# Dynamic convolution: VectorE's choice of experts behind the moments, ScalarE in another order, VectorE adds the first image

## The diff under test

In the first step VectorE adds the two expert outputs of image 0 itself, and GpSimd begins with image 1 once the scales of image 0 are there. VectorE's choice of experts (`choose`) is no longer ahead of the moments but interleaved with the scales behind them; the subtraction for image i+1 stands behind that, and the places of the rows behind the subtraction. TensorE's `positions` moves from behind tap 1 to behind taps 3 and 4, and the logits now also wait for the running sum. ScalarE normalises image i+1 in step i behind the copy of the convolution, where before it normalised image i+2 at the end of the step, and the exponential moves behind the copy of the transposed image.

```diff
             def c_step(i):
                 nxt = i + 1
                 if isinstance(i.b, int) and i.b == -1:
-                    for k in range(3):
+                    pool_e.wait_ge(sem("C_stats"), 1)
+                    for k in range(1, 3):
                         sum_rows(Img(k // 2, k % 2))
...
                 if some(i.b):
                     pe.wait_ge(sem("C_lg_read"), i.b)
+                    apart(pe)
+                    pe.wait_ge(sem("C_msum"), i.b)
...
                 if live(i, IMAGES):
                     taps(i, (1,))
-                if live(older, IMAGES):
-                    positions("C_", older)
...
                 if live(i, IMAGES):
                     taps(i, (3, 4))
+                if live(older, IMAGES):
+                    positions("C_", older)
...
             def c_step(i):
                 older, old, nxt = i + (-2), i + (-1), i + 1
-                if isinstance(i.b, int) and i.b == -1:
-                    c_normal(nxt)
                 if live(old, IMAGES):
...
                     act.activation(cacc, pair[old.u], ACT.Copy, scale=wd_up[:, old.u, :]).then_inc(sem("C_conv_copied"), 1)
-                if live(older, IMAGES):
-                    route_exp("C_", older)
+                if live(nxt, IMAGES):
+                    c_normal(nxt)
                 if live(nxt, IMAGES):
                     act.wait_ge(sem("C_cm_done"), nxt.b + 1)
...
                                    accum_out=pool[:, nxt.u, :]).then_inc(sem("C_inside"), 1)
+                if live(older, IMAGES):
+                    route_exp("C_", older)
+                if live(nxt, IMAGES):
                     act.wait_ge(sem("C_h_done"), nxt.b + 1)
...
-                if live(i + 2, IMAGES):
-                    c_normal(i + 2)
...
                 if isinstance(i.b, int) and i.b == -1:
+                    dst = tokens[:, 0:TPI, :]
+                    dve.wait_ge(sem("C_rows_loaded0"), 32)
+                    apart(dve)
+                    dve.tensor_tensor(dst, dst, ya[0], ALU.add).then_inc(sem("C_half_added"), 1)
+                    dve.wait_ge(sem("C_half_added"), 1)
+                    dve.tensor_tensor(dst, dst, yb[0], ALU.add).then_inc(sem("C_added"), 1)
                     dve.wait_ge(sem("C_added"), nxt.b + 1)
...
-                if has_older:
-                    choose(older)
                 if has_far:
...
-                if has_nxt:
-                    dve.wait_ge(sem("C_inside"), nxt.b + 1)
-                    v = vpad[nxt.u][:, :, 1:H + 1, 1:W + 1]
-                    dve.tensor_tensor(v[:, 1], tp.rearrange("p (h w) -> p h w", h=H), v[:, 0], ALU.subtract).then_inc(sem("C_low"), 1)
...
                 weave((has_old or has_far) and scales(i, part, eps, seen),
-                      has_older and place_rows(older))
+                      has_older and choose(older))
+                if has_nxt:
+                    dve.wait_ge(sem("C_inside"), nxt.b + 1)
+                    v = vpad[nxt.u][:, :, 1:H + 1, 1:W + 1]
+                    dve.tensor_tensor(v[:, 1], tp.rearrange("p (h w) -> p h w", h=H), v[:, 0], ALU.subtract).then_inc(sem("C_low"), 1)
+                weave(has_older and place_rows(older))
                 if has_nxt:
                     weave(tap_weights(nxt))
```

More of the change, by code:

```diff
@@ L2056, in choose @@
                 dve.tensor_tensor(shifted, lg, gate1_b.to_broadcast([P, TPI, E]), ALU.add).then_inc(sem("C_lg_read"), 1)
+                yield
                 dve.wait_ge(sem("C_lg_read"), i.b + 1)
                 dve.tensor_reduce(s8[0], shifted, AX_X, ALU.max).then_inc(sem("dve_steps"), 1)
-                dve.wait_ge(sem("dve_steps"), L.step())
+                seen = L.step()
+                yield
+                dve.wait_ge(sem("dve_steps"), seen)
                 dve.tensor_tensor(shifted, shifted, bcast(s8[0], E), ALU.subtract).then_inc(sem("C_shifted"), 1)
+                yield
                 dve.wait_ge(sem("C_shifted"), i.b + 1)
                 dve.scalar_tensor_tensor(out=tmp8, in0=shifted, scalar=0.0, in1=desc8, op0=ALU.is_equal, op1=ALU.mult).then_inc(sem("dve_steps"), 1)
-                dve.wait_ge(sem("dve_steps"), L.step())
+                seen = L.step()
+                yield
+                dve.wait_ge(sem("dve_steps"), seen)
                 dve.tensor_reduce(s8[3], tmp8, AX_X, ALU.max).then_inc(sem("dve_steps"), 1)
-                dve.wait_ge(sem("dve_steps"), L.step())
+                seen = L.step()
+                yield
+                dve.wait_ge(sem("dve_steps"), seen)
                 dve.tensor_tensor(mask, tmp8, bcast(s8[3], E), ALU.is_equal).then_inc(sem("C_mask_ready"), 1)
+                yield
             def place_rows(i):
```

## The program it belongs to

```python
def _L1_conv_ref(x, w1, b1, w2, b2):
    pooled = x.mean(axis=(2, 3))
    h = jax.nn.gelu(pooled @ w1.T + b1, approximate=False)
    wdyn = (h @ w2.T + b2).reshape(Bs, Cs, K * K)
    xp = jnp.pad(x, ((0, 0), (0, 0), (PAD, PAD), (PAD, PAD)), mode='reflect')
    out = jnp.zeros_like(x)
    for i in range(K):
        for j in range(K):
            idx = i * K + j
            out = out + xp[:, :, i:i + Hs, j:j + Ws] * wdyn[:, :, idx, None, None]
    return out

def _L1_ffn_ref(h, gate_w, gate_b, w1, b1, w2, b2):
    ...
    logits = x @ gate_w + gate_b
    probs = jax.nn.softmax(logits, axis=-1)
    idx = jnp.argmax(probs, axis=-1)
    prb = jnp.take_along_axis(probs, idx[:, None], axis=1)[:, 0]
    one_hot = jax.nn.one_hot(idx, E, dtype=jnp.float32)
    pos = (jnp.cumsum(one_hot, axis=0) * one_hot).sum(-1).astype(jnp.int32) - 1
    kept = pos < C
    ...

x = x + _L1_conv_ref(_ln_c(x), ...)      # _ln_c: mean and variance over the 128 channels of a pixel
t = _to_tokens(x)
t = t + _L1_ffn_ref(_ln_t(t), ...)
```

## Baseline

| | |
|---|---|
| median of 3 runs | 1973.59 us (1972.04 to 1975.29) |
| the profiled execution | 1975.22 us, span 1973.5 us |
| PE busy | 1689.5 us (86%) |
| DVE busy | 1473.1 us (75%) |
| ACT busy | 1015.7 us (51%) |
| POOL busy | 1052.3 us (53%) |
| taps of stage C (L994), 864 matmuls | from 1243.2 to 1578.2 us |

### Profiler output for the unedited kernel

One profiled execution on the slowest core, in us unless ns is written; L12 is line 12 of the kernel. 1 busy time (PEld: TensorE's weight loads), 2 busy tenths in 40 slices (PEclk: granted clock), 3 DMA queues, 4 the chain that ended last, 5 costly groups with the idle time before them and its releaser, 6 DMA issues.

```text
span 1973.5 us, 39089 instructions
## 1 busy us (share of the span) xinstructions
PE 1689.5 (86%) x9187; PEld 947.3 (48%) x9188; DVE 1473.1 (75%) x5238; ACT 1015.7 (51%) x1725; POOL 1052.3 (53%) x1198
## 2 busy tenths in 40 slices
PE   2698899999999579999999991799899859999957
PEld 1444444454444335555555551455555534444447
DVE  5777778878778667777777773877777558888856
ACT  1434444435444357777777771265666435555524
POOL 1003455455464567777777775346675436666620
PEclk8698889989999789999999996899999969999989
DMA  8600111111110232222222214212220023222146
GB/s 269 187 11 32 46 41 45 45 44 45 45 49 26 74 105 84 77 77 84 78 78 82 78 45 107 64 45 82 76 71 24 26 82 88 84 78 72 35 128 214
DMA packets 180067, 149.09 MB, mean 76 GB/s; under 512 B 19303, under 2 KB 161823, under 8 KB 179961
## 3 DMA queue, kind: packets, MB, share of 16 engines
q1 hardware_dynamic: 153336, 98.05, 17.9%
q0 software_dynamic: 26624, 49.93, 7.5%
HBM read 76.00 MB, written 77.34 MB: 78 GB/s over the span
## 4 chain that ended last, share of the span: by engine, by line
PE 64%; DVE 14%; ACT 8%; issue 6%; DMA 3%; POOL 2%; ACTq 1%; SPq 1%; DVEq 0%; POOLq 0%
PE banks L780 15%; PE banks L781 15%; PE banks L782 14%; PE banks L775 10%; PE banks L994 5%; ACT work L1111 5%; ACT work L1207 2%; PE banks L1004 2%; PE banks L792 1%; DVE small L1532 1%; POOL slot_rows L645 1%; DMA wb_h<-ffn_rows 1%; DVE small L1507 1%; ACTq L1206 1%; DVE small L1503 1%
## 5 line engine op out<-in xcount | busy, mean ns | idle before, releaser
L666 POOL DMA_INDIRECT ffn_rows<-work x448 | 485.9, 1085 | 237.1 <-issue 167.0
L645 POOL DMA_INDIRECT slot_rows<-work,small x384 | 385.7, 1005 | 331.5 <-issue 155.2
L775 PE MATMUL banks<-small,work 128*128 128x128 f32 x1216 | 178.5, 284 | 141.4 <-ACT work L1111 110.7
L1919 DVE TENSOR_TENSOR work<-work 128x512 f16<-128x512 f32 x376 | 261.4, 695 | 12.6
L780 PE MATMUL banks<-work,wb_h 128*128 128x512 f16 x648 | 247.2, 382 | 17.3 <-DVE work L1956 12.8
L782 PE MATMUL banks<-work,wb_l 128*128 128x512 f16 x648 | 247.4, 382 | 0.0
L781 PE MATMUL banks<-work,wb_h 128*128 128x512 f16 x648 | 247.3, 382 | 0.0
L775 PEld LDWEIGHTS banks<-small,work 128*128 128x128 f32 x1216 | 144.1, 146 | 209.7 <-issue 105.6
L1935 DVE SCALAR_TENSOR_TENSOR work<-banks,small,work 128x512 f32<-128x512 f32 x216 | 161.4, 747 | 102.8 <-ACT work L1221 101.9
L780 PE MATMUL banks<-work,wa_h 128*128 128x512 f16 x576 | 233.2, 405 | 2.8 <-issue 2.8
L781 PE MATMUL banks<-work,wa_h 128*128 128x512 f16 x576 | 232.7, 404 | 0.0
(11 more groups left out here) (337 smaller groups left out, 3173.2 us busy)
## 6 DMA issues: line engine op xcount, KB each, us to landing
wa_l<-slot_rows SPq DMA_DIRECT2D x112, 264.0 KB, 2.8
work<-ffn_rows SPq DMA_DIRECT2D x32, 512.0 KB, 5.2
work<-in_x SPq DMA_DIRECT2D x16, 512.0 KB, 3.3
ffn_rows<-small SPq DMA_DIRECT2D x32, 256.0 KB, 3.9
out_image<-work SPq DMA_DIRECT2D x16, 512.0 KB, 3.1
ffn_rows<-work POOLq DMA_INDIRECT x448, 2.2
slot_rows<-work,small POOLq DMA_INDIRECT x384, 2.3
slot_rows<-small SPq DMA_DIRECT2D x17, 264.0 KB, 3.7
```

The lines of the kernel that those rows point to most:

```text
L645: pool_e.indirect_dma_start(slots, bass.IndirectOffsetOnAxis(ap=slot_i[:, row_buffer(p, i, k), tt:tt + 1], axis=0), rows[row_buffer(p, i, ...
L666: pool_e.indirect_dma_start(dst, bass.IndirectOffsetOnAxis(ap=idg[old.v][:, qq, 0:1].bitcast(I32), axis=0), yt[old.u][:, qq, :], None, bou ...
L775: last = pe.transpose(dst[:, tt * P:(tt + 1) * P], x, ident)
L1919: dve.tensor_tensor(gl[i.u][:, j, :], g32[j], gh[i.u][:, j, :], ALU.subtract).then_inc(sem(p + "gl_done"), 1)
```

## Expected

The middle was taken to be bound by a loop of about 22 us through GpSimd's additions, over 20.7; 18 to 19 us ahead at step 3, about 13 given back, 3 to 4 returned: 9 us, hence 1964 us, range 1944 to 1975.

## On the chip

About level: a run takes 0.49% less time than it did.

The changed kernel takes 1963.99 us (median of 16 runs, 1960.59 to 1970.12), the kernel before 1973.54 us in the same runs (1970.19 to 1977.55): a ratio of 0.9951, 95% interval 0.9943 to 0.9960. That is 9.5 us, or 0.5%, faster, and right on the 1964 us forecast. The stages of the profile show how far the way there was the one forecast. A profile shows one execution: that of the changed kernel took 1966.7 us, 2.7 above its median, that of the kernel before 1975.2 us, 1.7 above. Step i is the one in which TensorE does the taps of image i. Its length in the table is the distance between two copies of the convolution by ScalarE (one a step), except where taps are named; all in us.

The account below looks back on a forecast made before the run.

Parts of the forecast that it names:

- small VectorE operations wait for GpSimd's additions: Dynamic convolution: GpSimd holds up VectorE; a small addition beside GpSimd's took 2.24 us, not 0.2.
- An undisturbed step of about 19.5 us: Middle of the convolution: with the scales some 2.7 us sooner, a step falls from 20.7 to about 19.5 us.
- The loop of about 22 us in the middle: Steps 3 to 12: additions end 16 us after the slots, then scales, subtraction, places; each step about 1.3 us slower.
- A lead of 18 to 19 us at step 3: Start of the convolution: earlier first taps and two shorter steps put the changed kernel 18 to 19 us ahead.
- The scales of the first image: Start, on VectorE: held up before the change, they should take 2.4 us instead of 8.6.
- step 1: Second step after the first taps: 26.3 us with the scales held up, should take 19.
- VectorE's own additions of the first image: Start: VectorE's first additions should save about 2.5 us.
- The first taps: Start of the convolution on TensorE: taps should begin near 1234 us instead of 1243.3.
- the step from there: First taps to the taps of step 1: 18.3 us before, should take 16.5.
- The end returns 3 to 4 us: Last three steps, without additions: about 1.1 us faster each, 3 to 4 us in all.
- the middle lost 1 us less: Steps 3 to 12: the forecast had the middle give back about 13 us of the lead.

## Afterwards

### Why the prediction was right, and where it was right only in sum

The main cause of the outcome: GpSimd's two additions a step hold up VectorE's small operations wherever the two meet, and the change moved the places where they meet. It takes them off the scales of the first image and of step 1, which brings most of the 12.2 us that are ahead at step 3, and puts them onto the scales and the choice in the middle, where 12.0 us are lost, in part by way of TensorE's clock; the last steps, which have no additions, give 7.1 us back. In all 7.3 us are ahead at the end of the taps, and the kernel went from 1973.54 to 1963.99 us. That the additions turn the middle into a loss is shown twice. With these additions moved into the middle of the scatters, the ten middle steps fell from 219.1 to 196.0 us and the kernel to 1943.9 us. With them cut to 4 of 128 channels, the ten steps took 192.1 us in the new order, but 207.1 us in the old one, which is what the old order takes with all additions. The same cut brought step 1 of the old order from 25.7 to 19.8 us, where the change has 19.6; and the first image's part of the change alone brought the first taps 6.6 us and the kernel 6.3 us forward.

- **That small VectorE operations wait for GpSimd's additions** was right, and carried the forecast. In the changed kernel a small scale operation took 2.21 us beside an addition of 2.34 us, and 0.17 us without one. The Trainium skill, "SBUF — State Buffer", section Who interferes with whom, says that a VectorE instruction with two SBUF inputs contends with a GpSimd instruction that reads SBUF, over a pair of ports that is locked exclusively. The runs agree, and the moments, with one input, took 1.64 us beside an addition as without.
- **An undisturbed step of about 19.5 us** was slightly high: 19.0 us in steps without additions, and 19.2 us on average with the additions cut to 4 channels.
- **The loop of about 22 us in the middle** was right as an average (21.9 us) but not as a mechanism; this is the term that was mis-sized. It was worked out as the time from the known slots (the rows' places) to the end of the next additions (16 us) plus scales, subtraction and places (6 us). In a long step the first part is as forecast, 15.9 us (slots at 1353.5, end of the additions at 1369.4), but the second is only 5.1 us (1348.4 to 1353.5), since VectorE gets some operations in before and between the two additions. The loop is about 21 us.
- **The clock was missing from the forecast.** TensorE waits 2 us for the mask, small matmuls follow, and the granted clock goes to half for several us: three of the ten steps took 24.3 to 25.9 us, and 27.1 us at half clock can have cost up to 13.5 us, half of them. With 16 matmuls put ahead of that wait the clock stayed at 1.00, no step was longer than 21.9 us, and the ten took 210.9 us instead of 219.1, in spite of the added work. So in the profiled execution at least 8 of the 12 us lost go back to the clock, the held-up loop being behind it as its trigger. That execution was 2.7 us above the median, and the kernel with the 16 matmuls took 1962.8 us, hardly less than the changed one; as an estimate from these, a typical execution loses nearer 5 us to the clock. Steps of 19.0 us follow the longest ones, because VectorE and GpSimd have drifted apart by then: behind the 24.3 us step the additions end at 1369.4 and the scales start at 1369.5. Hence an average near 22 us from steps that hardly ever were 22 us.
- **A lead of 18 to 19 us at step 3** was too much: 12.2 us. The scales of the first image came out as forecast (2.4 us instead of 8.6), and so did step 1 (19.2 us from taps to taps, 19 forecast). Three terms did not. VectorE's own additions of the first image were to save 2.5 us and saved 1.2 (the scales start at 1216.43 instead of 1217.62). The first taps came at 1239.2 us, not 1234: a scale operation of image 1 took 2.17 us, and GpSimd's additions of image 3 fell on the first image's tap weights and diagonals, for which the forecast had no term. And the step from there was to take 16.5 us and took 18.0. Making the additions of image 3 wait for the diagonals, in the version with the others amid the scatters, brought the first taps from 1241.3 to 1232.9 us and the kernel some 8 us.
- **The end returns 3 to 4 us** was right for the order itself, though 7.1 us were measured. The last three steps are 1.7, 1.4 and 4.1 us shorter. In the last one the profiled execution of the kernel before was at half clock for 7 us, behind a wait of 2.5 us for ScalarE's rows. The kernel with only the first image's part of the change has the same order there and waits 2.2 us, but kept its clock: its last three steps took 59.2 us, against 63.2 before and 56.0 in the changed kernel. So the order brings 3.2 us, and the other 3.9 us are the clock of one execution; how often it falls there is not known.

That the total came out at 1964 us is luck in part. The lead at the start was 6 to 7 us less than forecast, the middle lost 1 us less, and a fall of the clock that the forecast did not know put 3.9 us on the other side; that left 7.3 us at the end of the taps instead of 9, and the rest of the 9.5 us between the medians lies outside the steps that the forecast spoke of. The first image's part alone was worth 0.32% and the rest alone 0.24%, so the new order gained a little even with its loss in the middle. What stays open: how much of the middle's 12 us each of loop and clock would cost without the other, and why the clock fell in three of the ten steps and not in the other five with a wait for the mask. The runs bound the first and do not settle the second.

### What to carry to other kernels

When an order of VectorE is changed, write down beside it what GpSimd does at each moment, and which of VectorE's operations read two tensors from SBUF or are plain scalings: the same additions cost nothing, 1.4 or 2.3 us a step, by where they fell (207.1 us for ten steps with or without them, 220.7 instead of 207.1, 219.1 instead of 196.0). Here GpSimd's long work was best placed against VectorE's moments, and had to be moved together with them. And a wait of TensorE next to its small matmuls can cost more than its own length; look at the granted clock of the stretch behind it before pricing the wait.

### What the runs showed of the hardware that I had not expected

- The granted clock fell without any idle time of TensorE: behind 2.4 us of small matmuls (positions with 64 and fewer columns, then 18 passes of one column, one after the other) and 0.8 us of taps it was at 0.51, and six taps of 512 columns took up to 1.97 us instead of 1.46. With taps between the two groups, and without a wait, a step took 18.9 us at full clock.
- Scalings on VectorE with one tensor input were held up too: 2.87 and 2.64 us for 128x9 elements, and 4.99 us instead of 3.02 for 18 diagonals, beside GpSimd's additions; with two additions on them the 18 diagonals took 8.2 us. The first of these scalings has its start in the record 0.5 us ahead of the addition and ends with it, so the order of the starts in a trace does not tell who is held up. The Trainium skill's page named above counts such scalings among the operations that can take the shared ports when their operands meet its conditions; these rows agree.
- The additions held up neither the addition of a PSUM operand to the tokens (1.22 us with or without) nor the moments (1.64 us with or without).
